# Scores and values in 64x32 array tiles, one reciprocal root per tile, and a new order of the engines' work

### Which function is being tuned?

```python
def layer(x):                       # x: tokens x 128, 16 heads of 64, windows of 32
    q, k, v = split(shift_tokens(x) @ Wqkv[i])
    q = l2norm(q) * q_scale[i];  k = l2norm(k) * k_scale[i]
    q, k = rotary(q), rotary(k)
    # each window of 32 queries sees its own 32 keys and the 32 before it
    sim = where(mask, -inf, einsum('bhwie,bhwje->bhwij', q, look(k)) * 8)
    x = einsum('bhwij,bhwje->bhwie', softmax(sim), look(v)) @ Wo[i] + x
    xn = layernorm(shift_tokens(x)) * g + b
    a, gate = split(xn @ W1[i] + b1[i])
    return a * gelu(gate) @ W2[i] + b2[i] + x
```

### What does the change do?

Scores: each matmul is of one head, 64 rows and 32 columns of the array, so that a tile's scores take 8 positions. Masks are written by 8 matmuls of 64x32 each. Both halves of the heads are done in one go. Values: likewise one head per matmul; sums of 7 heads of each row group go to the two score banks, those of the last head of each to a tenant bank. `kT` and `v_win` lose their padding. GpSimd takes the reciprocal roots of all 32 norms of a tile in one series of steps instead of two series of 16, and scales q and k where they lie, in `qk[:, i % 2]`. `kT` is filled by one activation instead of two. All engines have a new order; that of TensorE is shown last.

```diff
-            def scores(i, g):
+            def scores(i):
...
-                nc.tensor.matmul(s_bank(g), ident16[:], pair_masks[:, pair_mask_at(plan.tile[i], s)], start=True, stop=False, skip_group_check=True)
-                for j in range(4 * g, 4 * g + 4):
+                for b in range(BLOCKS):
+                    for g in range(2):
+                        rows, at = slice(64 * g, 64 * g + 64), 64 * g + WINDOW * (b % 2)
+                        nc.tensor.matmul(s_bank(g)[WINDOW * b:WINDOW * (b + 1), :], ident16[rows, at:at + WINDOW],
+                                         pair_masks[rows, pair_mask_at(plan.tile[i], s, b // 2)],
+                                         start=True, stop=False, skip_group_check=True, tile_position=(64 * g, WINDOW * b))
+                for j in range(PAIRS):
                     for b in range(BLOCKS):
...
-                        last = nc.tensor.matmul(s_bank(g)[rows, at:at + P], qT[:, j, rows], keys,
-                                                start=False, stop=True, skip_group_check=True, tile_position=(0, WINDOW * b))
+                        for g in range(2):
...
+                            last = nc.tensor.matmul(s_bank(g)[queries, j * PAIR_KEYS:(j + 1) * PAIR_KEYS], qT[64 * g:64 * g + 64, j, queries], keys,
+                                                    start=False, stop=True, skip_group_check=True, tile_position=(64 * g, WINDOW * b))

+                head(1, BANKED, last_bank, VALUES).then_inc(last_of_second, 1)
+                for n in range(BANKED):
+                    head(0, n, s_bank(0), n * VALUES)
+                    last = head(1, n, s_bank(1), n * VALUES)
+                last.then_inc(banked_full, 1)
+                pe.wait_ge(last_of_second, plan.wholes[i + 1])
+                head(0, BANKED, last_bank, 0).then_inc(tenant_full, 1)

-            def root(i, half):
+            def root(i):
...
-                at = slice(HEADS * half + (0 if plan.whole(i) else HEADS // 2), HEADS * half + HEADS)
+                at = slice(0 if plan.whole(i) else HEADS, 2 * HEADS)

-                bank, at = filled(f"KT{half}", i).rearrange("p (j t) -> p j t", j=4), i % 2 * P
-                wait(act, s_full, plan.of_half(i, half) - 2)
-                for h2 in range(2):
-                    r = slice(64 * h2, 64 * h2 + 64)
-                    last = nc.scalar.activation(kT[r, 4 * half:4 * half + 4, h2, at:at + P], bank[r], ACT.Copy)
-                last.then_inc(kT_done, 1)
+                bank, at = filled(f"KT{half}", i), i % 2 * P
+                wait(act, s_full, plan.wholes[i])
+                nc.scalar.activation(kT[:, 4 * half:4 * half + 4, at:at + P], bank.rearrange("p (j t) -> p j t", j=4), ACT.Copy).then_inc(kT_done, 1)

             for i in plan.steps:
+                turn_k(i - 3, 1)
+                project(i - 2, "q", 1)
+                ffn_columns(i - 4)
+                scores(i - 3)
+                ffn_up(i - 4, 0)
+                ffn_up(i - 4, 1)
+                ffn_up(i - 4, 2)
+                ffn_down(i - 4)
+                project(i - 2, "v", 1)
+                turn_probs(i - 3, 0)
+                turn_probs(i - 3, 1)
+                project(i - 1, "k", 0)
+                times_v(i - 3)
+                project(i - 1, "q", 0)
+                project(i - 1, "v", 0)
+                turn_output(i - 3, 0)
+                turn_output(i - 3, 1)
+                turn_q(i - 2, 0)
+                turn_q(i - 2, 1)
+                times_wo(i - 3)
+                project(i - 1, "k", 1)
+                ffn_tokens(i - 3)
+                turn_k(i - 2, 0)
```

More of the change, by code:

```diff
@@ L35 @@
 VALUES = DHEAD + 1
-PARTS = [(0, 3), (3, 6), (6, 8)]
+GROUP_HEADS = HEADS // 2
+BANKED = GROUP_HEADS - 1
+PARTS = ["banked", "last"]
 MASKED = -1.0e30
@@ L87, in mask_at, with pair_mask_at, heads_of_group @@
     return slice(at * QUAD, (at + 1) * QUAD)
-def pair_mask_at(tile, slot):
-    at = EDGE_TILES.index(tile) + 1 if tile in EDGE_TILES else 0
-    return slice((2 * at + slot) * 512, (2 * at + slot + 1) * 512)
+def pair_mask_at(tile, slot, blocks):
+    at = 2 * (2 * (EDGE_TILES.index(tile) + 1 if tile in EDGE_TILES else 0) + slot) + blocks
+    return slice(at * 512, (at + 1) * 512)
+def heads_of_group(group):
+    return [4 * (n % 4) + 2 * group + n // 4 for n in range(GROUP_HEADS)]
 def wait(eng, sem, value):
@@ L186, in steps, with layernorm_to_columns @@
             self.step()
-def layernorm_to_columns(nc, base, xT, ident, psum, name, first, scratch=None, sync=None, gpsimd=None, shifted=False, keep=None, scalar=None):
+def layernorm_to_columns(nc, base, xT, ident, psum, name, first, scratch=None, sync=None, gpsimd=None, shifted=False, keep=None):
     with ExitStack() as ctx:
@@ L199, in layernorm_to_columns @@
         rstd, ta, tb = sb("rstd", [P, TILES]), sb("ta", [P, TILES]), sb("tb", [P, TILES])
-        summed, mean_done, reduced, var_done = (sem(x) for x in ("summed", "mean_done", "reduced", "var_done"))
+        averaged, reduced = sem("averaged"), sem("reduced")
         newton, normed, turned, evacuated = (sem(x) for x in ("newton", "normed", "turned", "evacuated"))
@@ L305, in __init__ @@
         self.closing = {first + size - 1: g for g, (first, size) in enumerate(self.groups)}
-        self.steps = range(-1, self.count + 3)
+        self.steps = range(self.count + 4)
         self.tenants = [t for i in self.steps for t in self.tenants_of_step(i)]
@@ L312, in tenants_of_step @@
         order = [
[L313 to L330, removed]
+            ("KT1", i - 3),
+            ("XN", i - 4),
+            ("H0", i - 4),
+            ("H1", i - 4),
+            ("H2", i - 4),
+            ("FO", i - 4),
+            ("PT0", i - 3),
+            ("PT1", i - 3),
+            ("V", i - 3),
+            ("OT0", i - 3),
+            ("OT1", i - 3),
+            ("QT0", i - 2),
+            ("QT1", i - 2),
+            ("WO", i - 3),
+            ("XT", i - 3),
+            ("KT0", i - 2),
         ]
@@ L520, in move_v @@
                     wait(sp, o_done, len(PARTS) * plan.wholes[i - 1])
-                now, before, into = v_tok[:, s, half, :], v_tok[:, 1 - s, half, :], v_win[64 * half:64 * half + 64, s, :, half, :]
+                now, before, into = v_tok[:, s, half, :], v_tok[:, 1 - s, half, :], v_win[64 * half:64 * half + 64, s, :, :]
                 own = 0 if s == 0 else WINDOW
@@ L565, in scores @@
                 s = i % 2
[L566 removed]
+                if constants_loaded and plan.wholes[i] == 0:
                     constants_loaded(pe)
[L568 to L571 removed]
@@ L572, in scores @@
-                for j in range(4 * g, 4 * g + 4):
-                    for b in range(BLOCKS):
[L574 to L579, removed]
-                        last = nc.tensor.matmul(s_bank(g)[rows, at:at + P], qT[:, j, rows], keys,
-                                                start=False, stop=True, skip_group_check=True, tile_position=(0, WINDOW * b))
+                wait(pe, lowered, 2 * plan.wholes[i])
@@ new lines, in scores @@
+                for j in range(PAIRS):
+                    for b in range(BLOCKS):
+                        for g in range(2):
+                            of_head = kT[64 * g:64 * g + 64, j, :]
+                            if s == 0 and b == 0:
+                                keys = of_head.rearrange("p (c r) -> p c r", r=WINDOW)[:, 0:2 * BLOCKS:2 * BLOCKS - 1, :]
+                            else:
+                                at = s * P + (b - 1) * WINDOW
+                                keys = of_head[:, at:at + PAIR_KEYS]
+                            queries = slice(WINDOW * b, WINDOW * (b + 1))
+                            last = nc.tensor.matmul(s_bank(g)[queries, j * PAIR_KEYS:(j + 1) * PAIR_KEYS], qT[64 * g:64 * g + 64, j, queries], keys,
+                                                    start=False, stop=True, skip_group_check=True, tile_position=(64 * g, WINDOW * b))
@@ L617, in turn_q @@
                 for j in range(4):
-                    last = nc.tensor.transpose(bank[:, j * P:(j + 1) * P], qk[:, 2 * half, j * P:(j + 1) * P], ident[:])
+                    last = nc.tensor.transpose(bank[:, j * P:(j + 1) * P], qk[:, i % 2, 2 * half, j * P:(j + 1) * P], ident[:])
                 last.then_inc(tenant_full, 1)
@@ L626, in turn_k @@
                 for j in range(4):
-                    last = nc.tensor.transpose(bank[:, j * P:(j + 1) * P], qk[:, 2 * half + 1, j * P:(j + 1) * P], ident[:])
+                    last = nc.tensor.transpose(bank[:, j * P:(j + 1) * P], qk[:, i % 2, 2 * half + 1, j * P:(j + 1) * P], ident[:])
                 last.then_inc(tenant_full, 1)
@@ L637, in turn_probs, with times_v, head @@
                 last.then_inc(tenant_full, 1)
-            def times_v(i, part):
+            def times_v(i):
                 if not plan.whole(i):
                     return
[L642 to L648, removed]
-                    for b in range(BLOCKS):
```

(132 more changed lines are left out.)

115 lines of the change are left out of this document (43 added, 72 removed).

### What does the profiler show before the change?

The page is one execution under the profiler, slowest core; times in us unless marked ns, Lnnn a source line. Parts: engine busy times, 40 slices in busy tenths (PEclk is TensorE's granted clock), DMA queues, the critical chain, the costliest instruction groups (busy, mean ns, idle before and its releaser), DMA issues. The chain is left out here.

```text
span 1017.7 us, 29599 instructions; the slowest of 8 cores (1012.2 to 1017.7 us)
## 1 busy us (share of the span) xinstructions
PE 935.9 (92%) x10554; PEld 663.0 (65%) x10554; DVE 765.6 (75%) x1665; ACT 672.0 (66%) x1197; POOL 778.0 (76%) x1715
## 2 busy tenths in 40 slices
PE   3799999999999999799998597699999999999986
PEld 1367677776767767476776466367777777676764
DVE  4578878878788886778887466578887878888773
ACT  5466767767677676567867242366767767677673
POOL 4888888888888888788886040688888888888870
PEclk9899999999999999999999788799999999999997
DMA  7721252315424233132212000821334434343220
GB/s 195 184 64 46 63 131 70 101 47 130 105 64 124 55 105 110 43 106 63 65 45 66 1 1 14 247 65 44 98 99 106 132 85 132 106 122 97 62 65 9
DMA packets 59912, 88.28 MB, mean 87 GB/s; under 512 B 10876, under 2 KB 30584, under 8 KB 58232
## 3 DMA queue, kind: packets, MB, share of 16 engines
q1 hardware_dynamic: 59768, 86.39, 31.6%
HBM read 36.10 MB, written 0.20 MB: 36 GB/s over the span
## 5 line engine op out<-in xcount | busy, mean ns | idle before, releaser
L559 PE MATMUL psum<-f_w_qkv,xT 128*128 128x512 f32 x580 | 303.8, 622 | 7.1 <-PEq L192 3.4
L1064 POOL TENSOR_TENSOR f_qk<-f_straight,f_rnorm 128x512 f32<-128x512 f32 x192 | 196.3, 1043 | 0.2
L868 DVE TENSOR_TENSOR f_straight<-psum,f_turn_tables 128x512 f32<-128x512 f32 x192 | 131.3, 684 | 84.0 <-ACT f_squares L769 83.9
L794 ACT ACTIVATE kT<-psum 64x512 f32<-64x512 f32 x196 | 116.2, 593 | 82.2 <-PE psum L627 81.0
L814 ACT ACTIVATE f_oT<-psum 128x512 f32<-128x512 f32 x94 | 56.3, 600 | 145.0 <-PE psum L662 144.9
L870 DVE TENSOR_TENSOR f_crossed<-psum,f_turn_tables 128x512 f32<-128x512 f32 x192 | 130.8, 681 | 0.0
L1052 POOL TENSOR_TENSOR f_straight<-f_straight,f_crossed 128x512 f32<-128x512 f32 x98 | 124.7, 1272 | 5.3 <-DVE f_crossed L870 5.3
L559 PEld LDWEIGHTS psum<-f_w_qkv,xT 128*128 128x128 f32 x580 | 93.7, 195 | 52.4 <-issue 38.2
L1046 POOL TENSOR_TENSOR f_straight<-f_straight,f_crossed 128x512 f32<-128x512 f32 x94 | 119.8, 1275 | 0.0
L651 PE MATMUL psum<-v_win,f_pT 128*32 128x130 f32 x3008 | 103.1, 275 | 4.1 <-DVE xT L1002 2.5
L674 PEld LDWEIGHTS psum<-f_oT,f_w_o 128*128 128x128 f32 x752 | 90.8, 192 | 23.9 <-issue 21.8
(11 more groups left out here) (138 smaller groups left out, 1850.0 us busy)
## 6 DMA issues: line engine op xcount, KB each, us to landing
v_win<-v_tok SPq DMA_DIRECT2D x282, 130.0 KB, 2.4
f_w_qkv<-in_Wqkv SPq DMA_DIRECT2D x12, 1024.0 KB, 7.4
v_win<-v_tok SPq DMA_DIRECT2D x188, 65.0 KB, 2.0
f_w_qkv<-in_Wqkv SPq DMA_DIRECT2D x12, 512.0 KB, 9.2
f_w_o<-in_Wo SPq DMA_DIRECT2D x12, 512.0 KB, 4.4
f_w<-in_W SPq DMA_DIRECT2D x12, 341.0 KB
f_qk_scales<-in_qk_scales SPq DMA_DIRECT2D x12, 128.0 KB, 3.6
f_w<-in_W SPq DMA_DIRECT2D x12, 128.0 KB
```

The lines of the kernel that those rows point to most:

```text
L559: nc.tensor.matmul(psum[:, "qkv".index(what), :], xT[:, column(t):column(t) + P], w_qkv[:, l % 2, at:at + 512], start=True, stop=True).the ...
L794: last = nc.scalar.activation(kT[r, 4 * half:4 * half + 4, h2, at:at + P], bank[r], ACT.Copy)
L868: dve.tensor_tensor(by_head(straight[:, c, :]), by_head(bank), cos.unsqueeze(1).broadcast_to([P, 8, DHEAD]), ALU.mult)
L1064: return pool.tensor_tensor(by_head(qk[:, c, :]), by_head(straight[:, c, :]), spread(rnorm[:, at:at + 8], [P, 8, DHEAD]), ALU.mult)
```

### How long did it take before?

| | |
|---|---|
| time, median of 3 (lowest to highest) | 1018.78 us (1018.28 to 1019.99) |
| profiled execution, span of the slowest core | 1017.7 us (cores 1012.2 to 1017.7) |
| granted TensorE clock, mean of that core | 0.971 |
| PE / PEld busy | 935.9 us (92%) / 663.0 us (65%) |
| DVE busy | 765.6 us (75%) |
| ACT busy | 672.0 us (66%) |
| POOL busy | 778.0 us (76%) |
| matmul instructions | 10554, of them 3008 for scores and 3008 for values |

### What happened to the run time?

The edit cost 12.7% of the run time.

The changed kernel takes 1149.18 us (median of 5, 1147.58 to 1175.42) against 1018.78 us. The ratio is 1.1273, 95% interval 1.1254 to 1.1292: slower by 12.7%, 130 us.

A forecast was written before the change was run, and what follows sets the result against it. TensorE was taken to bound both stacks. Between savings of 2.5 and 0.5 us a tile, 0.8 net of waits was chosen: 47 tiles give 38 us, 1018.8 - 38 = 981 us, 8 times in 10 between 920 and 1060.

The forecast's parts named there:

- TensorE bounds the kernel: Both stacks: TensorE busy 39.99 of 40 us; one 128-token tile takes 18.04 us, 47 tiles 848 us.
- Eight positions side by side: Scores and values: fall from 4.4 to about 2.2 us, masks save 0.3; 2.5 us saved a tile.
- with weight loads in series, 14 ns a pair: Scores and values: if each matmul needs its own serial load, pitch stays above some 14 ns; gain about 0.5 us.
- The new chain: Scores, maximum, exponential, turn, values in one piece per tile: leaves TensorE waiting for up to 1 us.
- Twelve steps less on GpSimd, two activations less on ScalarE: Off TensorE: GpSimd loses twelve steps of 0.22 to 0.26 us, ScalarE two halves of 594 ns.
- VectorE's load: Off TensorE: VectorE stays at about 14.4 us a tile, so no shorter period is possible.
- Between the two: Whole tile: a saving of 0.8 us net of waits, 47 times that 38 us, giving 981 us.
- The other side: Scores and values: 28 ns floor per load and matmul, 7.2 us instead of 4.4, ending near 1136 us; slower given 0.35.

### Why was the prediction wrong?

The prediction was 981 us, 920 to 1060; measured were 1149.18.

**The main cause** is the supply of instructions, which the prediction did not have. The change gives scores and values in twice as many matmuls (12032 matmul instructions instead of 6016), each with its weight load, in bursts of 256 instructions within 1.5 us, and TensorE's instructions arrive in blocks of 256, one 16 KB packet of the instruction queue each. A burst uses a block up before the next is there, and TensorE stands still for 1.5 to 3.6 us: in the changed kernel 30 of its 51 gaps of over 1.5 us stand at one and the same place modulo 256, and its waits for nothing but issue total 80 us, against 4 before. With half as many such matmuls, each of twice the columns, so that every other head's result is that of the wrong queries, and all else kept, the changed kernel took 1.0029 times the time of the kernel before (0.9971 to 1.0087) instead of 1.1273, and the issue waits fell to 4 us. So the number of matmuls costs a factor of 1.1273 / 1.0029 = 1.124, some 126 us: 76 us of issue waits; some 32 us because a burst of 128 small matmuls itself takes longer than one of half as many (scores 1.39 us and not 1.07, values 1.54 and not 1.17 from start to next start: 47 * 0.69); the remaining 18 us are not placed line by line. The granted clock can hold them: it fell to 0.5 at 18 of the 30 long stops of the slowest core, and those stretches are worth 34 us of full-speed clock at most, part of it spent waiting anyway. That was not tried by itself.

The Trainium skill, "Runtime: NRT & Kernel Launch", section "Instruction fetch mechanics", says that instructions are refilled in 16 KiB blocks of 256, the next while the current one executes, and that the cost of a boundary is "mostly hidden". The packets and the place of the gaps agree with the block. That the cost is hidden holds for the kernel before, whose gaps at the borders sum to 1 us, and not for these bursts, where they sum to 87 us, and the measurement decides.

Point by point:

- *TensorE bounds the kernel, 18.04 us a tile, 47 tiles.* Right. It is busy for 82% of the span now, and no other engine for more than 65%.
- *Eight positions side by side would save up to 2.5 us a tile; with weight loads in series, 14 ns a pair, 0.5.* They do run side by side: 128 score matmuls in 1.46 us are 11 ns each, with their weight loads. Masks, scores and values fell from 4.8 to 3.2 us a tile, 1.6 us; with half the matmuls to 2.5, near the full gain. The 14 ns stand in no run, and 256 pairs at 14 ns are 3.6 us against 4.4, so that the lower case was 0.8 us and not 0.5.
- *The new chain makes TensorE wait for up to 1 us a tile.* About right for the waits, but the new order costs twice that. In the kernel with half the matmuls masks, scores and values take 2.3 us a tile less than before and the tile is as long (17.97 us). 1.1 us of this are waits, ahead of the turn of the normalised tokens, the exponentials, the last product of the feed-forward part and the output; another 1.1 us went into the other matmuls, whose sum from start to next start, without the waits, rose from 13.3 to 14.4 us a tile (the projections alone from 5.4 to 5.9). Why they take longer in this order was not tried. With the old form of scores and values in the new order, which has one more wait (48.6 us for the keys), a tile took 20.57 us and the kernel 1.1023 times the time of before. So the new order used up all that the small tiles could save, and not even the kernel without the cuts is faster.
- *Twelve steps less on GpSimd, two activations less on ScalarE.* Right, and worth nothing in the end: POOL fell from 778.0 to 666.6 us and ACT from 672.0 to 634.2, both off the path. VectorE's load was 14.7 us a tile by the prediction's own row (32.64/40 of 18.04), not 14.4; nothing hung on it.
- *Between the two, 0.8 us a tile net: 981 us.* **This is the step that failed**: the sum put the supply of instructions at nothing, and the doubled matmuls cost 126 us. Apart from that term, the net of streaming and the new order is near zero (2.3 less 2.2 us), not 0.8, which alone would have kept the time at about 1022 us.
- *The other side: a floor near 28 ns for a load and a matmul, 1136 us.* The time was close, the mechanism wrong. That it came near was luck: it puts the loss into slower bursts, and the bursts got faster. The kernel before with each score and value matmul cut in two ran 64 in 1.10 us and 128 in 2.21, 17 ns each, as long as half as many had taken; after the change it is 11 ns. The 31 ns a matmul that the prediction took this from are of matmuls with 64-column weights, in the windowed attention, and tell nothing of 32-column ones in other positions. The Trainium skill, "TensorE: Matmul & The Clock Gate", section "Wait — 56ns, not 53.3ns?", states that start to start never falls below about 25 ns however few the columns are; here it is 11 ns where neighbours lie in different positions of the array, and the measurement decides.

What stays open is when a block's packet starts. In the changed kernel it started 1.3 us (median) after TensorE had entered the block before, but 5 to 8 us after it at 12 of the 30 long stops, and why is not known. A packet took 1.1 us, and in no kernel here did a block begin sooner than 1.2 us after its packet had landed; 1.3 + 1.1 + 1.2 = 3.6 us is thus an estimate of the least time that a block of 256 has to last. Where a block of the changed kernel was run through in 1.4 to 1.6 us, the stop behind it made 3.4 to 3.9 us of it, eight times, which agrees. Bursts stretched by one projection to some 2.6 us had 5 long gaps at the block's place left on the slowest core, and by two projections none, at the price of waits that the projections had covered in their old places: those kernels took 1.162 and 1.266 times the time of before. The doubled matmuls in the old order, where value bursts last 2.2 us, cost 2 to 3%.

### What carries over to other kernels?

Cost a change of tiling in instructions as well as in columns: count loads and matmuls of a burst, and ask how long 256 of them last; the estimate above for this kernel is 3.6 us. If one matmul can take two neighbours' columns, that may be worth more than the columns saved. And a projection that stands before a dependent group may be its cover: before moving it, ask which wait it hides.

### What did the runs show of the hardware?

- TensorE stood still for 1.5 to 3.6 us at borders of blocks of 256 instructions (30 times in one core), though the instruction queue was busy for only 0.8% of the DMA time; it went on 1.2 to 1.6 us after the 16 KB packet had landed.
- At 18 of these 30 stops the granted clock fell to 0.5; after one of them 12 matmuls took 2.93 us instead of 1.59.
- Matmuls of 64 columns with their weight loads started every 11 ns in eight positions of 64x32, and every 17 ns in four positions of 128x32.
- Two full-array matmuls put amid 128 of 64x32 made 2.69 us of what took 1.46 + 0.95 = 2.41 apart.
